# Sixteen tiles' shared expert moved behind the attention loop in pairs, selection issued earlier

### Which function is being tuned?

```python
x = x + xattn(layernorm(x), ctx, ctx, mask, ...)
xf = layernorm(x)
scores = sigmoid(xf @ gate_weight.T)
sfc = scores + e_score_correction_bias
# the best 4 groups of 8, then the best 6 experts in them; tw = their scores, normalised, times 2.5
for each expert e: routed += c_e * (silu(xf @ gate_e.T) * (xf @ up_e.T)) @ down_e.T
shared_out = (silu(xf @ shared_gate_w.T) * (xf @ shared_up_w.T)) @ shared_down_w.T
return x + routed + shared_out
```

### What does the change do?

The set of late tiles grows from 8 to 16: the last four, and three of every seven before (2, 4, 6, 9, 11, 13, 16, 18, 20, 23, 25, 27). The other 16 (`EARLY`) keep their shared expert in the loop. The late ones are done in 8 pairs through two pairs of PSUM banks: three pairs behind the rank products of the loop's last three steps, five beside the block table. Their first residuals stay in the area of the last 12 experts' down weights, so that four instead of seven loads of those weights are in the loop. On VectorE `expert_select` is issued ahead of the second half of the softmax's row maximum and shift. The counting of the last two tiles moves into the loop's last step.

```diff
@@ -36,10 +36,14 @@
 NPR = NTB // 2
 UA, UB = 4, 8
 WORK = 13056
-SE = 6
-TS = SE * B
 PACED = NT - 3
-NX = NT - B - TS
+OFFS = (2, 4, 6)
+LATE = [t for t in range(NT) if t >= NT - B or t % ((NT - B) // B) in OFFS]
+EARLY = [t for t in range(NT) if t not in LATE]
+NPL = len(LATE) // 2
+LOOPED = 3
+U0 = NT + 4 - LOOPED
+NX = len(LATE)
 
 
 def chunk_head(c):
@@ -206,13 +210,22 @@
         def x1_at(t):
             if t >= NT - B:
                 return vbf[:, t - (NT - B), 0:D]
-            slot = t % 4 if t < TS else t - TS
+            slot = EARLY.index(t) % B if t in EARLY else B + LATE.index(t)
             return x1w[:, slot * D:(slot + 1) * D]
 
-        def x1_pair(t):
+        def late_pair(p):
+            t0, t1 = LATE[2 * p:2 * p + 2]
+            return store.rearrange("p (t d) -> p t d", t=NT)[:, t0:t1 + 1:t1 - t0, :]
+
+        def x1_pair(p):
+            t = LATE[2 * p]
             if t >= NT - B:
                 return vbf[:, t - (NT - B):t - (NT - B) + 2, 0:D]
-            return x1w[:, (t - TS) * D:(t - TS + 2) * D].rearrange("p (b d) -> p b d", b=2)
+            return x1w[:, (B + 2 * p) * D:(B + 2 * p + 2) * D].rearrange("p (b d) -> p b d", b=2)
+
+        def late_ps(p, part):
+            return sc_ps[:, 2 * (1 - p % 2) + part, :]
+
         maskb, repb = maskb[0:C, :].bitcast(bf16), repb[0:C, :].bitcast(bf16)
         pTf = pT.rearrange("p a b -> p (a b)")
 
...
@@ -395,17 +405,26 @@
                     sp.dma_start(ahead[0:P, e0:e0 + 4, :],
                                  padrow[:, :].unsqueeze(1).broadcast_to([P, 4, D])).then_inc(pads_st, 16)
 
-            def step(tile):
+            def step(tile, n):
                 at_tile(tile, 0, ld_experts)
                 at_tile(tile, 0, st_pads)
             over_tiles(step)
 
+            need(sp, "sbase", len(EARLY) - 1)
+            ld_down(E - NX)
+
+            def ld_behind(i):
+                sp.wait_ge(S_["base"], 2 * i)
+                ld_down(E - NX + 4 * i)
+
+            ld_behind(1)
             need(sp, "tab", 0)
             sp.dma_start(tabd.rearrange("q e t -> e q t"),
                          tab[0:E, NT:6 * NT].rearrange("e (q t) -> e q t", q=5)).then_inc(S_["tab_st"], 16)
             need(sp, "tab_st", 0, 16)
             sp.dma_start(pc[:, :, :], tabd[0:2].rearrange("q e t -> q (e t)").rearrange("q (p c) -> p q c", p=P)
                          ).then_inc(S_["tab_ld"], 16)
+            ld_behind(2)
             sp.wait_ge(S_["table"], 2)
             sp.wait_ge(pads_st, 16 * E // 4)
             for one in scat:
@@ -440,10 +459,8 @@
 
             for j in range(RX):
                 ld_tile(j)
-            for s in range(SE, SB - 1):
-                need(sp, "base", s - SE, 2)
-                ld_down(E - NX + 4 * (s - SE))
-            need(sp, "base", SB - 1 - SE, 2)
+            ld_behind(3)
+            need(sp, "base", NPL - 1)
             ld_bc(2, bcA)
             ld_bc(4, bcB)
             for n in range(OUT0 + NT * TOPK // 2):
...
@@ -619,12 +636,21 @@
                 freed(a, "gate_add", t, 2)
                 a.activation(gexp[:, m % 2, :], lg_ps, ACT.Exp, scale=-1.0).then_inc(S_["gate_exp"], 1)
 
-            def step(tile):
+            def late_tanh(p):
+                need(a, "lup_ps", p)
+                a.activation(late_pair(p), late_ps(p, 0).rearrange("p (b d) -> p b d", b=2), ACT.Tanh, scale=0.5).then_inc(S_["lth"], 1)
+
+            def late_act(n):
+                if U0 < n <= U0 + LOOPED:
+                    late_tanh(n - 1 - U0)
+
+            def step(tile, n):
                 at_tile(tile, 2, ev_pT(1))
                 at_tile(tile, 1, exps)
                 at_tile(tile, 0, ev_q)
                 at_tile(tile, 4, ev_x2T)
                 at_tile(tile, 5, half_tanh)
+                late_act(n)
                 at_tile(tile, -1, norm1)
                 at_tile(tile, 1, ev_pT(2))
                 at_tile(tile, 4, gate_exp)
...
-                        a.wait_ge(S_["shh"], 4 * (s - SE - 1) + 2 * h + 2)
-                    a.activation(shg[:, h, :], ps8[2 * h], ACT.Tanh, scale=0.5).then_inc(S_["shg"], 1)
+            for p in range(LOOPED, NPL):
+                late_tanh(p)
 
             for one in scat:
                 a.wait_ge(one, 16 * TOPK * NT // 4)
...
@@ -867,39 +889,50 @@
                 last.then_inc(S_["up_ps"], 1)
 
             def dn(t, m, s):
-                if t >= TS:
+                if t not in EARLY:
                     return
-                need(pe, "hidt", t, 2)
+                need(pe, "hidt", EARLY.index(t), 2)
                 need(pe, "score_sub0", t + 5)
                 for k in range(KT):
                     last = mm(dn_ps, store[:, t * D + k * P:t * D + (k + 1) * P], wsdn[:, k, :], start=k == 0,
                               stop=k == KT - 1)
                 last.then_inc(S_["dn_ps"], 1)
 
-            def s_up(s, h, gs=(0, 1)):
-                xs = store[:, s * B * D:(s + 1) * B * D].rearrange("p (b k n) -> p k b n", b=B, k=KT)
-                if s > SE:
-                    pe.wait_ge(S_["shh"], 4 * (s - SE - 1) + 2 * h + 2)
-                for g in gs:
+            def late_up(p):
+                xs = late_pair(p).rearrange("p b (k n) -> p b k n", k=KT)
+                if p == 0:
+                    need(pe, "score_sub", NT - 1)
+                elif p == 1:
+                    need(pe, "hidt", len(EARLY) - 1, 2)
+                    need(pe, "sbase", len(EARLY) - 1)
+                else:
+                    need(pe, "lhid", p - 2, 2)
+                for part in (1, 0):
+                    if part == 0 and p >= 2:
+                        need(pe, "base", p - 2)
+                    for h in range(2):
+                        for k in range(KT):
+                            last = mm(late_ps(p, part).rearrange("p (b h n) -> p b h n", b=2, h=KT)[:, :, h, :],
+                                      wsgu[:, k, part * SI + h * P:part * SI + (h + 1) * P],
+                                      xs[:, :, k, :], start=k == 0, stop=k == KT - 1)
+                last.then_inc(S_["lup_ps"], 1)
+
+            def late_down(p):
+                need(pe, "lhid", p, 2)
+                for b in range(2):
+                    t = LATE[2 * p + b]
                     for k in range(KT):
-                        last = mm(ps8[2 * h + g].rearrange("p (b n) -> p b n", b=B),
-                                  wsgu[:, k, g * SI + h * P:g * SI + (h + 1) * P],
-                                  xs[:, k, :, :], start=k == 0, stop=k == KT - 1)
-                if 1 in gs:
-                    last.then_inc(S_["sg_ps"], 1)
-
-            def s_down(s):
-                need(pe, "shh", s - SE, 4)
-                for b in range(B):
-                    if b % 2 == 0 and s > SE:
-                        pe.wait_ge(S_["base"], 2 * (s - SE - 1) + b // 2 + 1)
-                    t = s * B + b
-                    for k in range(KT):
-                        last = mm(sy_ps[b // 2][:, (b % 2) * D:(b % 2 + 1) * D],
+                        last = mm(late_ps(p, 0)[:, b * D:(b + 1) * D],
                                   store[:, t * D + k * P:t * D + (k + 1) * P], wsdn[:, k, :],
                                   start=k == 0, stop=k == KT - 1)
-                    if b % 2 == 1:
-                        last.then_inc(S_["sy_ps"], 1)
+                last.then_inc(S_["ldn"], 1)
+
+            def late_pe(n):
+                p = n - U0
+                if 0 <= p < LOOPED:
+                    late_up(p)
+                    if p:
+                        late_down(p - 1)
 
             def count_chosen(t0, t1):
                 for t in range(t0, t1):
@@ -907,19 +940,15 @@
                 if t1 == NT:
                     last.then_inc(S_["cum_ps"], 1)
 
-            def s_early(t, m, s):
-                if t == NT - 3:
-                    pe.wait_ge(S_["score_sub"], NT)
-                if t >= NT - 3:
-                    i = t - (NT - 3)
-                    s_up(SE, i // 2, (i % 2,))
-
             def count_early(t, m, s):
                 if t == NT - 1:
-                    s_up(SE, 1, (1,))
                     count_chosen(0, NT - 2)
 
-            def step(tile):
+            def count_last(t, m, s):
+                if t == NT - 1:
+                    count_chosen(NT - 2, NT)
+
+            def step(tile, n):
                 at_tile(tile, 4, gate)
                 at_tile(tile, 0, qk)
                 at_tile(tile, -1, tr_x)
@@ -934,12 +963,13 @@
                 at_tile(tile, 0, v_chunks(6, NCH))
                 at_tile(tile, 4, up)
                 at_tile(tile, 5, dn)
-                at_tile(tile, 3, s_early)
                 at_tile(tile, 4, count_early)
                 at_tile(tile, 1, pv(0))
                 at_tile(tile, 1, pv(1))
                 at_tile(tile, 1, pv(2))
                 at_tile(tile, 4, rank)
+                at_tile(tile, 4, count_last)
+                late_pe(n)
                 at_tile(tile, 0, tr_p(2))
```

(100 more changed lines are left out.)

### Where does the old version spend its time?

The page is one execution under the profiler, slowest core; times in us unless marked ns, Lnnn a source line. Parts: engine busy times, 40 slices in busy tenths (PEclk is TensorE's granted clock), DMA queues, the critical chain, the costliest instruction groups (busy, mean ns, idle before and its releaser), DMA issues.

```text
span 778.4 us, 18465 instructions
## 1 busy us (share of the span) xinstructions
PE 724.1 (93%) x5768; PEld 646.6 (83%) x5768; DVE 526.1 (68%) x1623; ACT 391.6 (50%) x832; POOL 537.1 (69%) x788
## 2 busy tenths in 40 slices
PE   6799999999999999998779999999999999999960
PEld 3689889888989888874369999999999999999950
DVE  5887777777777787765624424777776776767763
ACT  2445444445444544541026666666666666666630
POOL 0126778778778777886710007888898888898985
PEclk9999999999999999997979999999999999999995
DMA  9313443333443323343355557898888988898962
GB/s 267 109 55 103 129 137 111 116 129 129 129 137 120 110 104 128 138 147 104 103 184 182 172 168 229 253 271 267 272 263 275 272 264 260 268 271 265 273 203 81
DMA packets 113424, 140.15 MB, mean 180 GB/s; under 512 B 16735, under 2 KB 100195, under 8 KB 113328
## 3 DMA queue, kind: packets, MB, share of 16 engines
q1 hardware_dynamic: 93240, 87.51, 36.4%
q0 software_dynamic: 18432, 50.36, 21.2%
q10 hardware_dynamic: 1656, 1.10, 0.5%
HBM read 75.98 MB, written 62.94 MB: 178 GB/s over the span
## 4 chain that ended last, share of the span: by engine, by line
POOL 40%; PE 30%; issue 13%; DMA 9%; DVE 4%; SPq 1%; POOLq 0%; ACT 0%; DVEq 0%
POOL rows L502 22%; PE sc_ps L994 16%; POOL work L492 9%; PE bank L1006 8%; DMA work<-yrows,dest 6%; POOL work L540 6%; PE sc_ps L978 4%; POOL rstd L512 2%; DMA store<-in_x 2%; DVE work L1460 1%; DMA work<-tabd 1%; SPq L423 1%; PE bank L804 1%; DVE work L1479 1%; DVE work L1144 1%
## 5 line engine op out<-in xcount | busy, mean ns | idle before, releaser
L994 PE MATMUL sc_ps<-work 128*128 128x128 f32 x1792 | 220.9, 277 | 0.8 <-issue 0.8
L540 POOL DMA_INDIRECT work<-yrows,dest x192 | 189.1, 985 | 35.1 <-POOL work L492 22.9
L994 PEld LDWEIGHTS sc_ps<-work 128*128 128x128 f32 x1792 | 211.4, 194 | 1.2 <-issue 1.1
L502 POOL DMA_INDIRECT rows<-work,dest x192 | 188.1, 979 | 34.9 <-issue 34.9
L492 POOL MEMSET work<- 128x304 f32 (+1 forms) x360 | 136.8, 380 | 78.5 <-DMA yrows<-work 76.1
L1006 PE MATMUL bank<-wdn,work 128*128 x448 | 115.6, 381 | 0.9 <-DVE work L1434 0.9
L1460 DVE SCALAR_TENSOR_TENSOR work<-work 128x256 f32<-128x256 f32 x160 | 76.8, 480 | 39.9 <-DMA work<-yrows,dest 37.3
L1434 DVE TENSOR_TENSOR work<-work,sc_ps 128x256 f32<-128x256 f32 x112 | 46.8, 418 | 79.2 <-ACT work L658 79.0
L680 ACT ACTIVATE work<-bank 128x512 f32<-128x512 f32 x112 | 66.9, 597 | 54.9 <-PE bank L1006 53.9
L1006 PEld LDWEIGHTS bank<-wdn,work 128*128 128x128 f32 x448 | 76.5, 191 | 7.6 <-issue 1.9
L590 ACT ACTIVATE work<-work 128x1232 f32<-128x1232 f32 x32 | 39.4, 1230 | 80.0 <-DVE work L1144 80.0
(11 more groups left out here) (168 smaller groups left out, 1094.7 us busy)
## 6 DMA issues: line engine op xcount, KB each, us to landing
work<-rows SPq DMA_DIRECT2D x224, 128.0 KB
yrows<-work SPq DMA_DIRECT2D x224, 128.0 KB
wgu<-in_egu SPq DMA_DIRECT2D x16, 512.0 KB, 4.1
store<-in_x SPq DMA_DIRECT2D x8, 512.0 KB, 12.1
wdn<-in_edn SPq DMA_DIRECT2D x8, 512.0 KB, 4.1
rows<-padrow SPq DMA_DIRECT2D x8, 512.0 KB
out<-work SPq DMA_DIRECT2D x32, 128.0 KB
rows<-work,dest POOLq DMA_INDIRECT x192, 2.6
```

The source lines that it names most:

```text
L502: pool.indirect_dma_start(rows[:, :], bass.IndirectOffsetOnAxis(ap=dest[:, t, k:k + 1], axis=0), rowb[:, m, :], None).then_inc(scat[m], 16)
L540: pool.indirect_dma_start(yg[:, g % RG, :], None, yrows[0:n * P, :], bass.IndirectOffsetOnAxis(ap=dest[:, t, k:k + 1], axis=0)).then_inc(l ...
L994: last = mm(ps8[2 + m % 2][:, (2 * w + g) * P:(2 * w + g + 1) * P], wst[w][m % 2][:, k * 2 * I + g * I:k * 2 * I + (g + 1) * I], xeT[:, m ...
```

### What were the times without the change?

| what | value |
|---|---|
| time, median of 3 runs | 779.74 us (776.66 to 779.97) |
| the profiled execution: its own time, its span | 780.2 us, 778.4 us |
| busy over the span: PE, DVE, ACT, POOL | 93%, 68%, 50%, 69% |
| 200 to 270 us (loop): PE busy, POOL busy, granted clock | 70.00 of 70.00 us, 56.00 us, 1.00 |
| 340 to 362 us (end of the loop): PE busy, granted clock | 17.80 of 22.00 us, 0.77 |
| 362 to 412 us (late shared expert, table, start of the experts): PE busy, granted clock | 39.31 of 50.00 us, 0.83 |

### Did it help?

Slower: a run takes 0.9% more time than it did.

The changed kernel took 787.71 us (median of 15 runs, 782.96 to 799.05) against 779.74 (15 runs). The ratio is 1.009 with a 95% interval of 1.0066 to 1.0115: slower, where a gain of 10 us was forecast. The ratio is taken over fast executions, without the one of 799.05 us, which ran at a granted clock of 0.941.

What follows compares the result with a forecast made beforehand. The loop, bound by TensorE at 10.58 us a tile, was to become bound by GpSimd at 9.54. Loop -22, longer queue +13.6, hidden loads -4, clock +2 gave -10: 769 us, between 759 and 779.

Steps and rivals of the forecast that it cites:

- down to GpSimd's 9.54 us: Attention loop: TensorE bound it at 10.58 us a tile; its mean falls to about 9.1, so GpSimd's 9.54 becomes the bound.
- 22 us from the loop: Attention loop: some 24 steps gain 1.04 us each, 25 at best, taken as 22 because full and half-empty steps alternate.
- the queue behind the last rank: From last rank product to last shared addition: about 39 us against 25.4 before, so the expert stage waits 13.6 longer.
- 2 for the clock: Late products behind the loop: a granted clock under 1, as in the drain before, would cost some 2 us more.
- The forecast return of 4 us: Start of the expert stage: scatter landing and first row loads become hidden, so about 4 us comes back.
- the expert stage moves rigidly: Expert stage: bound by TensorE at a fixed pitch, so it only shifts in time.
- The way to a loss that the forecast named as strongest: Behind the loop: five pairs run serially at a clock near 0.77, two buffers deep; 39 becomes about 60, total 788 us.
- The selection's move: Expert selection in the loop: moving it was forecast to be worth little in steady state; no size given.

### Why was the prediction wrong?

Marks used below: a rank product is a small TensorE product, one per tile, 0 to 31; rank 31 ends the loop. The hidden half is VectorE's multiplication between a tile's up and down products. The stage is the expert stage, reached at its first up product.

**The cause, outright.** The shared expert's products of sixteen tiles stand late, at the end of the loop and behind it, as 8 pairs, each 5.2 us of TensorE (3.45 + 1.73 in the chain of waits), one behind the other, and the expert stage may not start before the last one's addition. The time from rank 24 to the stage's first up product rose from 87.2 to 107.9 us, while the loop ahead of it fell only from 252.1 to 237.1. With all late products left out the kernel took 760.3 us against 777.4 before on the same chip, while the changed kernel stands at 1.009 of before: the queue costs 24 us, and the 17 us that are gained without it do not pay for it. Before, the 8 late tiles were nearly free, because their last addition (394.3 us) ended together with the scatters (last issue 392.31), which held the stage anyway: from rank 31 to the stage it was 32.6 us with them, and 31.8 in the run without any late products.

**Right: the loop was bound by TensorE and becomes faster, down to GpSimd's 9.54 us.** The steps with only down products show that pitch, 9.54 to 9.57, but for one behind a fall of the clock (10.17).

**Wrong in size: 22 us from the loop.** The forecast averaged TensorE's steps (9.1 us) and held them against GpSimd's 9.54. The steps do not average. A step with up products takes 9.83, one with up and down mostly 10.4 to 10.5; behind a step with up products alone TensorE waits 0.39 us ahead of the next scores for VectorE's hidden half. That this wait is what keeps it from running ahead into the lighter step is read from the trace; no run removed it. From rank 0 to rank 24 the gain was 15.1 us, and 11.9 to 17.4 in the other profiles with the same sixteen early tiles. Some steps lose more: after one such wait the granted clock was 0.50 between 270 and 272 us, and that step took 11.96. Ten such waits stand in this profile up to 330 us, and the clock fell behind three of them; the two falls ahead of rank 24 cost 0.6 and 1.6 us of GpSimd's pitch (10.17 against 9.54, 11.96 against 10.4), 2.2 of the 6.9 us that the loop fell short. From the first rank product to 330 us the other profiles with sixteen early tiles have one to three such falls, the two with twelve late tiles two and none. In the loop before, with TensorE busy for 70.00 of 70.00 us, the granted clock was 1.00. The Trainium skill, TensorE: Matmul & The Clock Gate, section "A second HAM failure mode: psum-queue depth-cycling", tells of a bf16 kernel whose frequent short idles between groups of matmuls make the gate swing between its two levels; the trace agrees in kind, with 0.39 us of idle time ahead of a fall, but not behind every such idle.

**Forgotten: the pairs between the last ranks.** The sum counted only what follows the last rank. Pair 0 and pair 1's up products stand ahead of it, and rank 30 to rank 31 took 12.25 us instead of 4.13, 3.82 of them a wait of TensorE for VectorE's selection, ahead of which VectorE now has a hidden half to do; rank 24 to rank 31 rose by 5.7. Their place is not the loss: with them put behind the last rank, that rank came 7.2 us sooner, the stage was reached at 409.8 us instead of 407.0, and the ratio was 1.0083.

**Right in kind, too small: the queue behind the last rank.** 39 us were forecast from the last rank to the last addition, 43.6 measured (359.33 to 402.9), against 25.4 before. Of the 4.6 us too few, pair 2's up products at the lower clock level explain 2.7 (6.17 us against 3.45; the forecast had 2 for the clock), and pair 7's down products waited 2.10 us for VectorE's hidden half. The forecast return of 4 us, from row loads hidden behind the queue, came to 3.2 (18.3 later at the addition, 15.1 at the first up product).

**Right: the expert stage moves rigidly.** 350.1 and 349.3 us from its first up product to the end of its last down product.

**The sum.** Forecast: -22 (loop) + 13.6 (longer queue behind the last rank) - 4 (row loads hidden) + 2 (clock) = -10; so 11.6 for all that follows the loop, where 20.8 were measured from rank 24 on. Measured -0.2 (start) - 15.1 + 5.7 + 15.1 = +5.5 at the first up product, +4.7 at the last down product. The tail of gathers was 3.2 shorter in this profile, hence +1.5 in its span. The profiled execution was the fastest of its kernel; the measured 0.9% is 7 us. The way to a loss that the forecast named as strongest, 60 us behind the last rank at a clock of 0.77 and 788 us in all, was the right place with the wrong size: it was 43.6 us, at a clock of 0.94. That its 788 lies next to the measured 787.71 is luck: 43.6 is nearer to the 39 of the main forecast than to 60.

**The selection's move** is no visible part of the loss: put back alone, the ratio stayed 1.009 (1.0051 to 1.0128), though the longer pitch of the loop fell from 9.83 to 9.70.

**Left open.** Why the typical execution is 6 us slower than the profiled one is only partly seen. Two other profiles with this set of tiles, one with the three first pairs behind the last rank and one with the selection put back, ended at 784.3 and 785.8 us of span against 779.9. They reached the stage 2.8 and 2.6 us later; from rank 24 to the stage they took 110.1 and 111.8 us against 107.9, and their tails of gathers were 24.3 and 26.4 us against 23.6. Each has one step of 12.6 or 12.7 us between rank products, but so has the profiled one (12.70), so that step is not the difference. Over the changed kernel's executions, the one of 799.05 us left aside, the time goes with the mean granted clock, from 781.69 us at 0.966 to 789.05 at 0.956; in which stretches it falls in the slower ones is not recorded. The fewer weight loads in the loop and the earlier counting were not tried alone.

### What carries over to other kernels?

Work taken out of a loop that it bounds is worth, per step, only the distance to the next bound, while behind the loop it costs nearly its full length once the gap that hid it is full: with two of the late pairs left out (10.4 us of TensorE) the stage came 9.0 us sooner after the last rank, though the time fell only by 6.4. The gap here, the 25 us of the scatters, was full with 8 late tiles. At 12 the ratio was 1.0104 and, measured again, 1.0068, at 16 it was 1.009: both lose, and the runs do not tell the two apart. Do not average heavy and light steps against a second engine's pitch unless the buffers let the first engine run ahead; this last is read from the trace and was not tried alone.

### What did the runs show of the hardware?

- TensorE's granted clock fell to 0.50 for some 2 us after a wait of 0.39 us in a loop that was otherwise 97% busy (68.20 of 70.00 us from 200 to 270); such a step took 12.7 us between rank products, against 11.1 for a like one without the fall. Seven of ten such waits in the same profile had no fall behind them.
- The first rank product came at 62.0 to 73.0 us in profiles whose code up to there differs in nothing that runs so early but the selection's place: a spread of 11 us before the loop is in step, larger than most differences that were tested.
- The gathers' tail behind the last down product was 26.8 us before and 23.6 after, with the same instructions, and 24.2 to 26.4 in the six other profiles; the one with 26.4 has the changed kernel's code but for the selection's place, so executions of nearly the same code differ by 2.8 us here.
